# Two-layer transformer, 8 cores: counted sequences projected turned from centred weights, their squares summed on TensorE, attention sums scaled by GpSimd

## The chip, the cores and the metric

One Trainium2 chip (trn2), eight cores, one program on all of them. The time is that of the slowest core, in microseconds of the device, for one execution. Each core produces the output of its own sequence. A difference of about 0.2% (1.05 us) is what a measurement of this kernel can tell from no change.

## What is computed

Eight sequences of 512 tokens with 128 features go through two layers. Cut to what matters (`D` = 128, `H` = 16 heads of 8, `E` = 8 experts, capacity = all tokens / 8):

```python
x = x + attn0(layernorm(x))        # softmax(q k^T / sqrt(8)) v, then out @ w_proj + b_proj
x = x + moe(layernorm(x))          # logits = ln(x) @ Wr + br; the best expert by argmax;
                                   # pos = cumsum of the mask over ALL tokens of all sequences; kept if pos < C
x = x + attn1(layernorm(x))
x = x + fp4_ffn(layernorm(x))
```

The running count `pos` couples the sequences: a core has to know how many tokens of the sequences before its own chose each expert. So each core runs layer 0's attention and the routing for all eight sequences, but needs of the seven others only the chosen expert of each token.

## The kernel before

**Units.** The core's own sequence is unit 0 (`OWN`). Units 1 to 7 are the seven other sequences, called *counted*: attention of layer 0, projection, layer norm, router logits, argmax, and a tally. Unit 8 (`LAST`) is layer 1 for the own sequence and ends in the quantized feed-forward network. A unit's attention is 64 steps (`U`), one for each tile of 128 keys by 512 queries of one head. Work is written by step: `START[unit] + at` is the step of a piece, and `pieces_of(unit)` lists the pieces. Every engine walks the same steps in order and does its own share of each piece; semaphores join the engines. Nothing is scheduled at run time.

**A pair of steps on TensorE.** The scores are computed twice. First (line 1188, into `ps_s`, three buffers of two banks) for the row maxima, which VectorE takes by one reduction per pair (line 1413, `negmax`). Then, `LAG` = 26 steps later and turned (keys on partitions), with the negated maximum as a further row of the contraction (line 1184, into `ps_ring`); ScalarE exponentiates them (line 1002, `prob`). Both use half of the array's rows and are issued in turns. `ps_ring` has `RING` = 3 banks, of which a pair of turned tiles takes two. Every second pair, four matmuls with 32 output columns each (line 1204) add a block of probabilities times values into `ps_pv`. GpSimd splits the maxima into three bf16 parts (lines 661 to 671, `negsplit`), TensorE turns them (line 1227), ScalarE copies them, and a DMA puts them in place.

**Fillers.** All other matmuls are put between the pairs and share the ring of three banks: `xT`, `q`, `k`, `v`, `proj`, the second `xT`, `logits` and, in units 2 to 5, the experts' hidden layer `h` of the own sequence (lines 1326 and 1328). In what follows, one *round* is the stretch from the start of one probability block (line 1204) to the start of the next: two pairs of steps, and usually one filler.

**End of a counted unit, before.** VectorE turns the sums out of `ps_pv` (line 1452), takes the reciprocals of the row sums (line 1456), multiplies (line 1462, `oscale`, twice per unit), and turns back (line 1468, `oback`, step 98). TensorE projects in two halves at steps 104 and 108, which are steps 40 and 44 of the next unit (line 1268). VectorE adds residual and bias (line 1479), takes the statistics (lines 1432 and 1439); GpSimd makes the reciprocal deviation, centres and scales (lines 910, 912, 697, 699). TensorE transposes the result at step 128 (line 1119), ScalarE copies it, TensorE makes the logits at step 136 (line 1293), ScalarE adds the bias, VectorE turns them (line 1493) and routes from step 141 on. Only unit 7 has the shorter form: projection from centred weights `wo_c`, turned, with squares for the variance, and the deviation applied to the logits.

**What sets the order.** The step tables, quoted here as they are before:

```python
PROJECT_BESIDE = [(104, ("proj", 0)), (108, ("proj", 1))]
ROUTE_BESIDE = [(112, ("stats", 2)), (114, ("ln", 2)), (128, ("xT", 2)), (136, ("logits",)), (141, ("top",)),
                (144, ("equal",)), (146, ("rank",)), (148, ("argmax",)), (150, ("tally",))]
```

After unit 7's scores end (its step 64 is global step 512) comes a tail in which only turned tiles, probability blocks and fillers are left. There GpSimd also rounds the weights of the feed-forward network (`WEIGHTS`, lines 962 to 971), and VectorE has its share of that.

Of the kernel before, what the change touches and what calls it, by code (L numbers as in the profile page):

```python
# [6 lines left out]
P = 128  # L7
T, D = 512, 128
# [62 lines left out]
    (44, "o"), (46, "osum"), (48, "oscale"))] + [(98, ("oback",))]  # L71
# [4 lines left out]
PROJECT_BESIDE = [(104, ("proj", 0)), (108, ("proj", 1))]  # L76
# [23 lines left out]
ROUTE_BESIDE = [(112, ("stats", 2)), (114, ("ln", 2)), (128, ("xT", 2)), (136, ("logits",)), (141, ("top",)),  # L100
                (144, ("equal",)), (146, ("rank",)), (148, ("argmax",)), (150, ("tally",))]
# [49 lines left out]

def halved(kind, unit):
    return OWN < unit < LAST if kind in ("q", "k", "v") else kind == "proj" and unit < LAST - 1
# [14 lines left out]
def pieces_of(unit):  # L168
    if unit == OWN + 1:

        return sorted([(-START[unit] - 32, ("load",))] + ATTENTION + PROJECT_BESIDE + PREPARE_BESIDE[1:]
                      + ROUTE_BESIDE, key=lambda s: s[0])
# [4 lines left out]
            + ([] if unit == LAST else PROJECT_BESIDE if halved("proj", unit) else PROJECT_LAST if unit == LAST - 1 else PROJECT)  # L177
# [103 lines left out]
def layer_of(unit):  # L281
    return int(unit == LAST)
# [42 lines left out]
def logits_turned(unit):  # L325


    return OWN < unit < LAST - 1


# [47 lines left out]
def two_layers(nc, x, wq0, wk0, wv0, wp0, bp0, wr, br, w1, b1, w2, b2,  # L378
               wq1, bq1, wk1, bk1, wv1, bv1, wo1, bo1, wg, wu, wd, earlier, out):
    with ExitStack() as ctx:  # L380
# [26 lines left out]
        wr_sb = wr_wide[:, 0:E]  # L407
        br_column = sb("br_column", [P, 1])
# [52 lines left out]
        logit = logit_wide[:, :, 0:E]  # L461
        behind = sb("behind", [P, NT, E])
# [75 lines left out]
        logits_ready = sem("logits_ready")  # L538
        top_ready = sem("top_ready")
# [140 lines left out]
        def elementwise(engine, op, step, piece, unit):  # L680
# [6 lines left out]
            if kind == "ln":  # L687
# [7 lines left out]
                else:  # L695
                    engine.drain()
                    op.tensor_tensor(xc[:], norm_of(n, unit)[:], bcast(moments[:, n, :, 0], D), ALU.subtract)
                    engine.drain()
                    last = op.tensor_tensor(xn[:], xc[:], bcast(rstd[:, n, :], D), ALU.mult)  # L699
# [19 lines left out]
            if kind == "xb":  # L719
# [6 lines left out]
                if unit >= 2:  # L726

                    wait_all_copied(engine, "proj", unit - 2)
                layer = layer_of(unit)
                if unit == LAST - 1:  # L730

                    engine.wait_ge(centred[0], 3)
                    op.tensor_tensor(xb[unit % 2][:], x0[:], bcast(moments[:, 0, :, 0], D), ALU.subtract)
                    engine.drain()
                    op.tensor_tensor(xb[unit % 2][:], xb[unit % 2][:],
                                     bo_c[0][:].unsqueeze(1).to_broadcast([P, NT, D]), ALU.add).then_inc(xb_ready, 1)
# [995 lines left out]
```

## Time and profile before

| what | value |
|---|---|
| time, median of 3 runs | 524.31 us (524.28 to 525.12) |
| span of the profiled execution, slowest core (core 3) | 523.1 us |
| that execution's own time | not listed beside its span; the median lies 1.2 us above the span |
| spans of the eight cores | 520.8 to 523.1 us |
| PE, DVE, ACT, POOL busy | 90%, 86%, 68%, 37% |

PE is TensorE (PEld its weight loads), DVE VectorE, ACT ScalarE, POOL GpSimd. A matmul's end is modelled, so a busy PE is no measure of its peak; the distance between the starts of like instructions is safer, and the prediction uses that. A matmul on float32 operands shows as two records, a transpose as one.

### The profile page before, as it was taken

Reading aid. Unit: us, or ns where it says so; the run is one execution under the profiler, and the core shown is the slowest. Engines: PE = TensorE matmul, PEld = TensorE weight load, DVE = VectorE, ACT = ScalarE, POOL = GpSimd, SP = SyncE. Lnnn points to the kernel's source line nnn. Section 1 sums busy time; section 2 is a strip of 40 time slices with the busy share of each in tenths; the row PEclk is TensorE's granted clock in tenths of the full one; section 3 lists DMA queues with packets and bytes.
Section 4 is the critical chain, followed back from the end, with each engine's and each line's share of the span. In section 5 each row is a group of like instructions: output and inputs, shape, how many; then the busy total and the mean of one; then the engine's idle time right before and its main releaser. Section 6 shows DMA issues by size and latency. Waiting matters only on the chain.

```text
span 523.1 us, 9837 instructions; the slowest of 8 cores (520.8 to 523.1 us)
## 1 busy us (share of the span) xinstructions
PE 473.3 (90%) x3160; PEld 153.9 (29%) x3160; DVE 450.1 (86%) x663; ACT 355.3 (68%) x746; POOL 195.6 (37%) x351
## 2 busy tenths in 40 slices
PE   7789889997999999999999999998889966897985
PEld 3122222231332233223323222221234731121443
DVE  5698999998899999999999999999987538884386
ACT  3038788887888878887888888788777120878321
POOL 5827133714643173346307433711145033111024
PEclk9799999999999999999999999999999989799999
DMA  1423311032013103111420311031000005000000
GB/s 40 99 52 112 83 33 32 15 78 66 3 44 76 38 2 89 41 31 27 108 63 2 86 40 36 21 76 41 1 7 9 1 7 115 1 3 4 0 2 20
DMA packets 25842, 21.00 MB, mean 40 GB/s; under 512 B 8312, under 2 KB 23360, under 8 KB 25792
## 3 DMA queue, kind: packets, MB, share of 16 engines
q1 hardware_dynamic: 24832, 19.59, 16.1%
q10 hardware_dynamic: 960, 0.79, 0.7%
q8 instruction: 26, 0.43, 0.3%
q14 instruction: 24, 0.20, 0.1%
HBM read 4.43 MB, written 0.26 MB: 9 GB/s over the span
## 4 chain that ended last, share of the span: by engine, by line
PE 62%; issue 13%; DVE 11%; ACT 5%; POOLq 4%; DMA 2%; POOL 1%; DVEq 0%; SPq 0%; ACTq 0%
PE ps_pv L1204 22%; PE ps_ring L1184 19%; DVE negmax L1413 7%; ACT prob L1002 5%; PE ps_s L1188 4%; PE ps_ring L1279 4%; PE ps_ring L1326 2%; PE ps_ring L1119 2%; PE ps_ring L1288 2%; PE ps_ring L1268 1%; PE ps_s L1336 1%; DVE stats L1432 1%; PE ps_ring L1227 1%; POOLq L686 1%; PE ps_pv L1125 1%
## 5 line engine op out<-in xcount | busy, mean ns | idle before, releaser
L1413 DVE TENSOR_REDUCE negmax<-ps_s 128x2 f32<-128x1024 f32 x288 | 344.6, 1212 | 27.2 <-PE ps_s L1188 22.0
L1002 ACT ACTIVATE prob<-ps_ring 128x512 f32<-128x512 f32 x576 | 309.5, 603 | 65.5 <-PE ps_ring L1184 59.9
L1184 PE MATMUL ps_ring<-qkx 64*128 64x512 bf16 x576 | 189.0, 387 | 18.0 <-DVE negmax L1413 7.0
L1188 PE MATMUL ps_s<-qkx 64*128 64x512 bf16 x576 | 187.5, 390 | 6.0 <-DMA qkx<-parts 3.7
L1204 PE MATMUL ps_pv<-prob,vx 128*32 128x512 f32 (+1 forms) x1248 | 157.0, 579 | 3.4 <-ACT prob L1002 1.2
L1184 PEld LDWEIGHTS ps_ring<-qkx 64*128 64x128 bf16 x576 | 42.2, 93 | 184.6 <-issue 83.6
L661 POOL TENSOR_TENSOR negparts<-negmax,one 128x16 bf16<-128x16 f32 (+1 forms) x40 | 10.1, 251 | 192.5 <-DVE negmax L1413 177.7
L1125 PE MATMUL ps_pv<-zeros,identb 128*128 128x512 bf16 x125 | 37.6, 427 | 9.7 <-POOL identb L866 2.6
L1188 PEld LDWEIGHTS ps_s<-qkx 64*128 64x128 bf16 x576 | 40.4, 93 | 15.0 <-DVE negmax L1413 6.6
L1012 ACT ACTIVATE negT<-ps_ring 64x128 bf16<-64x128 bf16 (+1 forms) x38 | 10.3, 270 | 43.5 <-PE ps_ring L1227 43.5
L1204 PEld LDWEIGHTS ps_pv<-prob,vx 128*32 128x32 f32 x1248 | 25.5, 109 | 44.1 <-issue 27.8
L1452 DVE STREAM_TRANSPOSE pv_turned<-ps_pv 128x512 f32<-128x512 f32 x18 | 12.7, 707 | 12.8 <-PE ps_pv L1204 12.8
L663 POOL TENSOR_TENSOR qk_rest<-qk_f,parts 128x512 f32<-128x512 f32 x15 | 17.3, 1155 | 8.4 <-ACT qk_f L1048 6.2
L1125 PEld LDWEIGHTS ps_pv<-zeros,identb 128*128 128x128 bf16 x125 | 11.3, 103 | 28.7 <-issue 17.7
L671 POOL TENSOR_TENSOR parts<-qk_rest,parts 128x512 bf16<-128x512 f32 x15 | 17.4, 1158 | 2.5 <-issue 2.5
L912 POOL TENSOR_TENSOR rstd<-var_eps,power 128x4 f32<-128x4 f32 x16 | 16.5, 1034 | 2.4
L910 POOL TENSOR_SCALAR var_eps<-moments 128x4 f32<-128x4 f32 x16 | 3.8, 235 | 35.0 <-DVE moments L1439 34.8
L661 POOL TENSOR_TENSOR parts<-qk_f,one 128x512 bf16<-128x512 f32 x14 | 14.6, 1040 | 5.8 <-ACT prob L1002 4.6
L699 POOL TENSOR_TENSOR xn<-xc,rstd 128x512 f32<-128x512 f32 x14 | 14.5, 1039 | 2.3 <-issue 0.5
L1227 PEld LDWEIGHTS ps_ring<-identb,negparts 128*128 128x128 bf16 x38 | 3.6, 95 | 33.2 <-issue 25.8
L1279 PE MATMUL ps_ring<-xT,wk 128*128 128x256 f32 (+1 forms) x32 | 11.9, 453 | 0.7 <-issue 0.7
L1048 ACT ACTIVATE qk_f<-ps_ring 128x256 f32<-128x256 f32 x28 | 11.0, 392 | 1.6 <-PE ps_ring L1279 1.6
(254 smaller groups left out, 443.8 us busy)
## 6 DMA issues: line engine op xcount, KB each, us to landing
qkx<-parts SPq DMA_DIRECT2D x204, 64.0 KB, 2.0
x_before<-in_x SPq DMA_DIRECT2D x8, 256.0 KB, 3.2
qkx<-negT SPq DMA_DIRECT2D x72, 8.0 KB
w_sb<-in_w SPq DMA_DIRECT2D x2, 512.0 KB
qkx<-zeros SPq DMA_DIRECT2D x28, 32.0 KB, 1.9
qkx<-parts ACTq DMA_DIRECT2D x12, 64.0 KB, 2.2
raw<-in_wd SPq DMA_DIRECT2D x1, 176.0 KB, 4.1
wv<-in_wv SPq DMA_DIRECT2D x2, 64.0 KB, 3.1
```

The lines of the kernel that those rows point to most:

```text
L661: op.tensor_tensor(part(0), src, one[:].to_broadcast(list(src.shape)), ALU.mult).then_inc(done, 1)
L663: op.tensor_tensor(rest, src, part(0), ALU.subtract)
L671: op.tensor_tensor(part(2), rest, part(1), ALU.subtract).then_inc(done, 1)
L699: last = op.tensor_tensor(xn[:], xc[:], bcast(rstd[:, n, :], D), ALU.mult)
L912: gp.tensor_tensor(rstd[:, n, :], var_eps[:, n, :], power[:], ALU.pow)\
L1002: sc.activation(prob[:, b % P_RING, hh, :], ps_side[bank], ACT.Exp).then_inc(copied[bank], 1)
L1125: te.matmul(ps_pv[:], identb[:], zeros[:], start=True, stop=True)
L1184: te.matmul(ps_side[bank], kx[slot][rows, h2, P * kt:P * (kt + 1)], qx[slot][rows, h2, :], start=True, stop=True).then_inc(filled[bank], 1)
L1188: last = te.matmul(out, q, k, start=True, stop=True)
L1204: last = te.matmul(ps_pv[SQUARE * hh:SQUARE * (hh + 1), cols], window(unit % 2, kt, HG * g + hh), prob[:, b % P_RING, hh, cols], start=(g ...
L1279: te.matmul(ps[:, tokens_of(piece)], wqk[layer]["qk".index(kind)][:], xT[:, tokens_of(piece)], start=True, stop=True)\
L1413: ve.tensor_reduce(negmax[:, unit % 2, u + 1 - PAIR:u + 1], ps_s[pair_place(unit, u)][:], X, ALU.max, negate=True).then_inc(max_done, 1)
```

## The change

Units 1 to 6 take a form close to that of unit 7. `xb` is now made from the centred input `xc` (kept from the first layer norm) and the centred bias. Per half, TensorE adds the two 128x128 pieces of `xb`, turned by a product with the identity, and `wo_c` by `oT` for 256 tokens, into one bank; ScalarE copies it to `xT_routed`, which is then the centred, unnormalized activation, turned. GpSimd squares it. At step 128 TensorE makes the logits and, with a column of ones, the sums of squares in the same 32-row blocks. ScalarE copies, VectorE turns, and GpSimd makes the reciprocal deviation and applies it and the bias (`scale`). VectorE's residual additions, statistics and aggregates of these units go, and so do GpSimd's centring and scaling and TensorE's transposes. For units 0 to 6 `oscale` moves to GpSimd, and `oback` goes from step 98 to 99. Unit 0's projection is one piece at step 100 instead of two at 104 and 108. The load of the next input no longer waits for `xb`.

```diff
@@
-    (44, "o"), (46, "osum"), (48, "oscale"))] + [(98, ("oback",))]
+    (44, "o"), (46, "osum"), (48, "oscale"))] + [(99, ("oback",))]
@@
-PROJECT_BESIDE = [(104, ("proj", 0)), (108, ("proj", 1))]
+PROJECT_BESIDE = [(104, ("projT", 0)), (108, ("projT", 1))]
@@
-ROUTE_BESIDE = [(112, ("stats", 2)), (114, ("ln", 2)), (128, ("xT", 2)), (136, ("logits",)), (141, ("top",)),
-                (144, ("equal",)), (146, ("rank",)), (148, ("argmax",)), (150, ("tally",))]
+ROUTE_BESIDE = [(116, ("squares",)), (128, ("logits",)), (133, ("scale",)), (138, ("top",)),
+                (141, ("equal",)), (144, ("rank",)), (146, ("argmax",)), (148, ("tally",))]
@@
 def halved(kind, unit):
-    return OWN < unit < LAST if kind in ("q", "k", "v") else kind == "proj" and unit < LAST - 1
+    return OWN < unit < LAST if kind in ("q", "k", "v") else kind == "projT" and logits_turned(unit)
@@
+        beside = [(-2 if s[1] == ("xb",) else s[0], s[1]) for s in PREPARE_BESIDE[1:]]
+        return sorted([(-START[unit] - 32, ("load",))] + ATTENTION + PROJECT_BESIDE + beside
                       + ROUTE_BESIDE, key=lambda s: s[0])
@@
-                    op.tensor_tensor(xc[:], norm_of(n, unit)[:], bcast(moments[:, n, :, 0], D), ALU.subtract)
+
+                    less = xg if n == 2 else xc
+                    op.tensor_tensor(less[:], norm_of(n, unit)[:], bcast(moments[:, n, :, 0], D), ALU.subtract)
@@
-                if unit == LAST - 1:
+                if OWN < unit < LAST:
 
                     engine.wait_ge(centred[0], 3)
...
+                    op.tensor_tensor(xb[unit % 2][:], xc[:], bo_c[0][:].unsqueeze(1).to_broadcast([P, NT, D]),
+                                     ALU.add).then_inc(xb_ready, 1)
@@
-                            sp.wait_ge(xb_ready, unit)
+                            sp.wait_ge(xb_ready, 1)
+                            sp.wait_ge(xn_ready[0], unit)
@@
+                gp.memset(ones_wide[:], 0.0)
...
+                gp.memset(ones_wide[:, E:E + 1], 1.0)
@@
+                    if kind == "squares":
+
+                        wait_all_copied(pool, "projT", unit)
+                        gp.tensor_tensor(squares[:], xT_routed[:], xT_routed[:], ALU.mult).then_inc(squares_ready, 1)
+                    if kind == "scale":
+
+                        pool.wait_ge(logits_ready, unit)
+                        gp.tensor_scalar(var_eps[:, 2, :], logit_square, 1.0 / D, EPS, ALU.mult, ALU.add)
+                        pool.drain()
+                        gp.tensor_tensor(rstd[:, 2, :], var_eps[:, 2, :], power[:], ALU.pow).then_inc(rstd_ready[2], 1)
+                        pool.drain()
+                        gp.tensor_tensor(logit, logit, bcast(rstd[:, 2, :], E), ALU.mult)
+                        pool.drain()
+                        gp.tensor_tensor(logit, logit, br_sb[:].unsqueeze(1).to_broadcast([P, NT, E]), ALU.add)\
+                          .then_inc(logits_scaled, 1)
+                    if kind == "oscale" and unit < LAST - 1:
+                        f = piece[1]
+
+                        pool.wait_ge(rsum_ready, upto("o", unit, f))
+                        if unit > OWN:
+
+                            pool.wait_ge(oT_ready, unit)
+                        values = slice(WITH * DH * f, WITH * DH * (f + 1))
+                        gp.tensor_tensor(o_sb[:, :, values].rearrange("p b (n d) -> p b n d", n=WITH),
+                                         pv_turned[:, :, 0:WITH * DH].rearrange("p b (n d) -> p b n d", n=WITH),
+                                         bcast(rsum[:], DH), ALU.mult).then_inc(o_scaled, 1)
@@
+                    if kind == "projT" and logits_turned(unit):
+                        tokens = tokens_of(piece)
+                        wait_filled(act, piece, unit)
+                        sc.activation(xT_routed[:, tokens], ps[:, tokens], ACT.Copy).then_inc(ps_copied, 1)
@@
+                    elif kind == "projT" and logits_turned(unit):
+
+                        if unit == OWN + 1:
+                            pe.wait_ge(centred[0], 3)
+                        pe.wait_ge(xb_ready, unit + 1)
+                        pe.wait_ge(oT_ready, unit + 1)
+                        tokens = tokens_of(piece)
+                        for t in range(NT)[tiles_of(piece)]:
+                            te.matmul(ps[:, P * t:P * (t + 1)], xb[unit % 2][:, t, :], ident[:],
+                                      start=(t == tiles_of(piece).start), stop=False)
+                        te.matmul(ps[:, tokens], wo_c[0][:], oT[:, tokens], start=False, stop=True)\
+                          .then_inc(ps_filled, 1)
@@
                     if kind == "logits" and logits_turned(unit):
+
+                        wait_all_copied(pe, "projT", unit)
+                        pe.wait_ge(squares_ready, unit)
                         for t in range(NT):
-                            last = te.matmul(ps[SQUARE * t:SQUARE * (t + 1), 0:P], wr_wide[:],
-                                             xT_routed[:, P * t:P * (t + 1)], start=True, stop=True)
+                            te.matmul(ps[SQUARE * t:SQUARE * (t + 1), 0:P], wr_wide[:],
+                                      xT_routed[:, P * t:P * (t + 1)], start=True, stop=False)
+                        for t in range(NT):
+                            last = te.matmul(ps[SQUARE * t:SQUARE * (t + 1), 0:P], ones_wide[:],
+                                             squares[:, P * t:P * (t + 1)], start=False, stop=True)
@@
-                    if kind == "oscale":
+                    if kind == "oscale" and unit >= LAST - 1:
@@
-                    if kind == "proj" and unit < LAST - 1:
+                    if kind == "proj" and unit == OWN:
...
-                            dve.wait_ge(logits_ready, unit)
+                            dve.wait_ge(logits_scaled, unit)
```

Three places show how the rows move. The first is **TensorE, the half of a counted unit's projection** (step 104, the same again at 108); `ps_pv<-prob,vx` is the probability block. Before:

```order
L1204 MATMUL ps_pv<-prob,vx 32x512 x4
L1184 MATMUL ps_ring<-qkx 128x512
L1188 MATMUL ps_s<-qkx 128x512
L1184 MATMUL ps_ring<-qkx 128x512
L1188 MATMUL ps_s<-qkx 128x512
L1268 MATMUL ps_ring<-wo,oT 128x128 x2
```

And now:

```order
L1243 MATMUL ps_pv<-prob,vx 32x512 x4
L1223 MATMUL ps_ring<-qkx 128x512
L1227 MATMUL ps_s<-qkx 128x512
L1223 MATMUL ps_ring<-qkx 128x512
L1227 MATMUL ps_s<-qkx 128x512
L1298 MATMUL ps_ring<-ident,xb 128x128 x2
L1300 MATMUL ps_ring<-oT,wo_c 128x256
```

Two float32 matmuls of 128 columns became two of 128 and one of 256, in the same place.

The second is **GpSimd, from a counted unit's own end to the third quarter of the maxima of the next** (`o_sb` is `oscale`; `var_eps` to `xn` the next layer norm). Before, and then now:

```order
L699 TENSOR_TENSOR xn<-xc,rstd 128x512
L738 TENSOR_TENSOR xb<-x_before,bo 128x512
L661 TENSOR_TENSOR negparts<-negmax,one 128x2x2x4
L663 TENSOR_TENSOR negrest<-negmax,negparts 128x16
L669 TENSOR_SCALAR negparts<-negrest 128x2x2x4
L671 TENSOR_TENSOR negparts<-negrest,negparts 128x2x2x4
L910 TENSOR_SCALAR var_eps<-moments 128x4
```

```order
L740 TENSOR_TENSOR xb<-xc,bo_c 128x512
L943 TENSOR_TENSOR squares<-xT_routed 128x512
L666 TENSOR_TENSOR negparts<-negmax,one 128x2x2x4
L668 TENSOR_TENSOR negrest<-negmax,negparts 128x16
L674 TENSOR_SCALAR negparts<-negrest 128x2x2x4
L676 TENSOR_TENSOR negparts<-negrest,negparts 128x2x2x4
L963 TENSOR_TENSOR o_sb<-pv_turned,rsum 128x16x16
L947 TENSOR_SCALAR var_eps<-logit_wide 128x4
L949 TENSOR_TENSOR rstd<-var_eps,power 128x4
L951 TENSOR_TENSOR logit_wide<-logit_wide,rstd 128x4x8
L953 TENSOR_TENSOR logit_wide<-logit_wide,br_sb 128x4x8
L918 TENSOR_SCALAR var_eps<-moments 128x4
```

The layer norm of the next unit's input now stands behind `oscale` and the four instructions of `scale`.

The third is **VectorE in the tail, where its last reduction of the scores is done**; `wamax` to `wrec` are the weights' scales, for which GpSimd waits. Before, and then now:

```order
L1462 TENSOR_TENSOR o_sb<-pv_turned,rsum 128x16x16
L1378 TENSOR_REDUCE wamax<-raw 128x72
L1381 TENSOR_SCALAR wscale<-wamax 128x72
L1392 RECIPROCAL wrec<-wscale 128x72
L1385 TENSOR_SCALAR wrec<-wrec 128x72
L1576 TENSOR_SCALAR routed<-ps_s,gate 128x128
L1493 STREAM_TRANSPOSE logit_wide<-logitT 128x128
```

```order
L1547 STREAM_TRANSPOSE logit_wide<-logitT 128x128
L1519 TENSOR_TENSOR o_sb<-pv_turned,rsum 128x16x16
L1435 TENSOR_REDUCE wamax<-raw 128x72
L1438 TENSOR_SCALAR wscale<-wamax 128x72
L1449 RECIPROCAL wrec<-wscale 128x72
L1442 TENSOR_SCALAR wrec<-wrec 128x72
L1630 TENSOR_SCALAR routed<-ps_s,gate 128x128
L1569 TENSOR_REDUCE top<-logit_wide 128x4
```

The turn of unit 6's logits went ahead of the weights' scales.

## Rows read from the trace of the kernel before

**Rows 1.** Page, part 1: busy us, share of the span, instructions.
```profile
PE 473.3 (90%) x3160; PEld 153.9 (29%) x3160; DVE 450.1 (86%) x663; ACT 355.3 (68%) x746; POOL 195.6 (37%) x351
```
**Rows 2.** Windows of core 3: start:end, us, busy us (instructions) by engine, granted clock, DMA.
```profile
185.00:330.00 145.00, 143.21 (x975) 42.85 (x975) 138.08 (x199) 120.21 (x252) 64.64 (x113) 1.00 0.21 47
330.00:386.00 56.00, 50.32 (x363) 12.35 (x361) 54.55 (x77) 45.68 (x91) 14.70 (x31) 1.00 0.15 33
```
**Rows 3.** Waits of PE over the span: waiting group, releaser: us, times, longest.
```profile
PE ps_ring L1184 <- DVE negmax L1413: 7.0, 12, 1.1
```
**Rows 4.** Timeline of PE, a round with a projection half: start, us, instruction, times.
```profile
185.32 1.07 PE L1204 MATMUL ps_pv<-prob,vx 128*32 128x512 f32 x8
...
186.85 0.71 PE L1268 MATMUL ps_ring<-wo,oT 128*128 128x128 f32 x4
187.50 0.39 PE L1184 MATMUL ps_ring<-qkx 64*128 64x512 bf16 x1
...
188.20 1.07 PE L1204 MATMUL ps_pv<-prob,vx 128*32 128x512 f32 x8
```
**Rows 5.** The same, a round without filler, and a logits filler with its wait.
```profile
304.56 1.06 PE L1204 MATMUL ps_pv<-prob,vx 128*32 128x512 f32 x8
...
307.12 1.07 PE L1204 MATMUL ps_pv<-prob,vx 128*32 128x512 f32 x8
...
210.22 0.43 PE L1293 MATMUL ps_ring<-xT_routed,wr_wide 128*32 128x128 f32 x8
210.85 0.37 PE L1184 MATMUL ps_ring<-qkx 64*128 64x512 bf16 x1 [0.20 <-ACT prob L1002]
```
**Rows 6.** The same, an expert filler and the pair behind it.
```profile
192.61 0.70 PE L1326 MATMUL ps_ring<-xgT,w_sb 128*128 128x256 f32 x2
193.35 0.39 PE L1184 MATMUL ps_ring<-qkx 64*128 64x512 bf16 x1
193.96 1.06 PE L1204 MATMUL ps_pv<-prob,vx 128*32 128x512 f32 x8
```
**Rows 7.** The same, a round with two fillers in one place.
```profile
135.04 1.06 PE L1204 MATMUL ps_pv<-prob,vx 128*32 128x512 f32 x8
136.74 0.66 PE L1119 MATMUL ps_ring<-ident,xg 128*128 128x128 f32 x4
137.91 0.39 PE L1184 MATMUL ps_ring<-qkx 64*128 64x512 bf16 x1
138.57 0.64 PE L1204 MATMUL ps_pv<-prob,vx 128*32 128x512 f32 x4
```
**Rows 8.** Timeline of PE in the tail: float32 matmuls back to back.
```profile
408.65 1.16 PE L1248 MATMUL ps_s<-wo_c,oT 128*128 128x128 f32 x8 [0.49 <-DVE oT L1468]
409.64 1.02 PE L1252 MATMUL ps_s<-oT,wo_c 128*128 128x512 f32 x2
```
**Rows 9.** Groups by form, DVE: group, times, busy us, mean ns, idle before.
```profile
L1462 DVE TENSOR_TENSOR o_sb<-pv_turned,rsum 128x256 f32<-128x256 f32 x18 | 7.4, 410 | 0.1
L1432 DVE BATCH_NORM_STATS2 stats<-x_after 128x6 f32<-128x128 f32 x24 | 5.2, 277 | 0.0
```
**Rows 10.** Timeline of PE: the first and last of ten waits for maxima.
```profile
63.76 0.39 PE L1184 MATMUL ps_ring<-qkx 64*128 64x512 bf16 x1 [0.68 <-DVE negmax L1413]
...
381.93 0.37 PE L1184 MATMUL ps_ring<-qkx 64*128 64x512 bf16 x1 [0.56 <-DVE negmax L1413]
```
**Rows 11.** Groups by form, POOL.
```profile
L699 POOL TENSOR_TENSOR xn<-xc,rstd 128x512 f32<-128x512 f32 x14 | 14.5, 1039 | 2.3 <-issue 0.5
L912 POOL TENSOR_TENSOR rstd<-var_eps,power 128x4 f32<-128x4 f32 x16 | 16.5, 1034 | 2.4
```
**Rows 12.** Timeline of DVE: the turn back to `oT`, and the tail.
```profile
182.32 0.70 DVE L1468 STREAM_TRANSPOSE oT<-o_sb 128x512 f32<-128x512 f32 x1
...
397.37 2.63 DVE L1530 TENSOR_TENSOR rank<-equal,behind 128x32 f32<-128x32 f32 x1
406.28 0.72 DVE L1452 STREAM_TRANSPOSE pv_turned<-ps_pv 128x512 f32<-128x512 f32 x1 [0.46 <-PE ps_pv L1204]
```

More of the change, by code:

```diff
@@ L149, with logits_turned @@
 }
+def logits_turned(unit):
+    return OWN < unit < LAST - 1
 def halved(kind, unit):
-    return OWN < unit < LAST if kind in ("q", "k", "v") else kind == "proj" and unit < LAST - 1
+    return OWN < unit < LAST if kind in ("q", "k", "v") else kind == "projT" and logits_turned(unit)
 def parts_of(kind, unit):
@@ L176, in pieces_of @@
     return ((ATTENTION_LAST if unit == LAST else ATTENTION)
-            + ([] if unit == LAST else PROJECT_BESIDE if halved("proj", unit) else PROJECT_LAST if unit == LAST - 1 else PROJECT)
+            + ([] if unit == LAST else PROJECT_BESIDE if logits_turned(unit) else PROJECT_LAST if unit == LAST - 1 else PROJECT)
             + (PREPARE_LAST + GATED if unit == LAST else PREPARE if unit == OWN else beside)
@@ L696, in elementwise @@
                     engine.drain()
-                    op.tensor_tensor(xc[:], norm_of(n, unit)[:], bcast(moments[:, n, :, 0], D), ALU.subtract)
+                    less = xg if n == 2 else xc
+                    op.tensor_tensor(less[:], norm_of(n, unit)[:], bcast(moments[:, n, :, 0], D), ALU.subtract)
                     engine.drain()
-                    last = op.tensor_tensor(xn[:], xc[:], bcast(rstd[:, n, :], D), ALU.mult)
+                    last = op.tensor_tensor(xn[:], less[:], bcast(rstd[:, n, :], D), ALU.mult)
                 last.then_inc(xn_ready[n], 1)
@@ L726, in elementwise @@
                 if unit >= 2:
-                    wait_all_copied(engine, "proj", unit - 2)
+                    wait_all_copied(engine, "projT" if logits_turned(unit - 2) else "proj", unit - 2)
                 layer = layer_of(unit)
-                if unit == LAST - 1:
+                if OWN < unit < LAST:
                     engine.wait_ge(centred[0], 3)
[L733 to L736, printed above, removed]
+                    op.tensor_tensor(xb[unit % 2][:], xc[:], bo_c[0][:].unsqueeze(1).to_broadcast([P, NT, D]),
+                                     ALU.add).then_inc(xb_ready, 1)
                     return
@@ L1062, in _ @@
                             act.wait_ge(logits_ready, unit - 1)
-                        sc.activation(logitT[:], ps[:, 0:P], ACT.Identity, bias=br_column[:]).then_inc(ps_copied, 1)
+                        sc.activation(logitT[:], ps[:, 0:P], ACT.Copy).then_inc(ps_copied, 1)
                     if kind == "expl":
@@ L1111, in wait_side_free @@
                     pe.wait_ge(max_done, done)
-                source = (("xT", layer_of(unit)) if piece[0] in ("q", "k", "v") else
+                source = (None if piece == ("logits",) and logits_turned(unit) else
+                          ("xT", layer_of(unit)) if piece[0] in ("q", "k", "v") else
                           ("projT",) if (piece, unit) == (("logits",), LAST - 1) else SOURCE.get(piece))
@@ L1472, in _ @@
                         ve.tensor_copy(xT_routed[:], ps_side[bank][:]).then_inc(copied[bank], 1)
-                    if kind == "proj" and unit < LAST - 1:
+                    if kind == "proj" and unit == OWN:
                         wait_filled(dve, piece, unit)
                         dve.wait_ge(xb_ready, unit + 1)
-                        after = x1_own if unit == OWN else x1
-                        ts = tiles_of(piece)
-                        ve.tensor_tensor(after[:, ts, :], ps[:].rearrange("p (t d) -> p t d", t=NT)[:, ts, :],
-                                         xb[slot][:, ts, :], ALU.add)\
+                        ve.tensor_tensor(x1_own[:], ps[:].rearrange("p (t d) -> p t d", t=NT), xb[slot][:], ALU.add)\
                           .then_inc(ps_copied, 1)
```

7 lines of the change are left out of this document (4 added, 3 removed).

## The prediction

> **What bounds the kernel now.** The span is 523.1 us on the slowest core; the median of the runs, 524.31, lies 1.2 above it. The sum below is made against the span, and 1.2 is added at the end. I read the page's busy shares first: TensorE 90%, VectorE 86% [rows 1]. That does not say which of the two gives way, so I cut the span into stretches. From 185 to 330 TensorE is busy 143.2 of 145 us and VectorE 138.1; from 330 to 386 it is the other way round, 50.3 against 54.6 of 56 [rows 2]. Then the waits: on the whole span TensorE's turned matmuls wait 7.0 us for VectorE's maxima, in 12 waits [rows 3], and none of the twelve lies between 137 and 330.
>
> The unit of account is the round, from one probability block to the next. Its length hardly varies. With a projection half in it, it takes 188.20 - 185.32 = 2.88 us [rows 4]. Without a filler it takes 307.12 - 304.56 = 2.56 [rows 5]. A turn of the split maxima ahead of it adds 0.17: 136.74 - 135.04 = 1.70 up to the filler [rows 7], against 186.85 - 185.32 = 1.53 [rows 4]. The reader is to see that the filler costs less than it lasts: the projection half holds the engine from 186.85 to 187.50, 0.65 us [rows 4], and the round is 0.32 longer. The reason stands behind a short filler, the old logits: 0.43 us, and then a wait of 0.20 for ScalarE's exponential [rows 5], because the next pair needs the banks that the last pair filled. The experts' filler, from 192.61 to 193.35, is 0.74 long, with 0.61 from there to the block [rows 6], and its round is 2.88 as well. So a filler up to about 0.74 us costs a round 0.32, and what is longer adds its whole excess. The dearest sample is a round with two fillers in one place, 136.74 to 137.91, 1.17 us: it takes 138.57 - 135.04 = 3.53, or 3.36 without the turn [rows 7].
>
> From 137 to 286 every round has a filler, and each stands at this floor. There VectorE's work is hidden, and only TensorE's fillers count.
>
> **The change, part by part.**
>
> *Projection halves* (12: two in each of units 1 to 6). Two float32 matmuls of 128 columns become two of 128 and one of 256, so twice the columns. The old two hold TensorE 0.65 us [rows 4]. Four of 128 columns, back to back, run from 408.65 to 409.64, 0.99 us [rows 8], which is the lower bound of the new filler; the two fillers of rows 7, four transposes and 256 columns, took 1.17, the upper bound. I take 1.08. The round is then 1.53 up to the filler, 1.08, and 0.64 for the second pair (0.61 behind the filler of rows 6, 0.66 behind that of rows 7): 3.25 instead of 2.88. That is 12 x 0.37 = **+4.4**. By 0.99 with 0.61 behind it, it is 12 x 0.25 = 3.0; by 1.17 with 0.66, 12 x 0.48 = 5.8.
>
> The Trainium skill ("FP8 and Floating Point Precision", section "TensorE Precision Notes") says that a true FP32 product takes four passes through the array. At the full clock that is 0.85 us for the 512 columns of a new half. By that alone the round would be 3.02, and this term 1.7 instead of 4.4. The trace agrees for one instruction of 512 columns, which took 1.02 modelled in two records [rows 8], but adds weight loads where there are several.
>
> *Transposes and logits* (units 1 to 5 inside the loop). Before there are two fillers, the transposes of `xn` and the logits, in two rounds of 2.88. Now the logits stand with the squares' sums in the first, and the second is empty: 5 x -0.32 = **-1.6**. The new filler is 0.43 [rows 5] and about as much again less what overlaps, 0.7 to 0.86, at the edge of what is free: 5 x 0.04 = **+0.2** (0 to 0.6). Unit 6's lies in the tail, below.
>
> *Unit 0's projection.* Two halves become one piece in a round that already has a `k` half. Filler 0.99 + about 0.45, so the round grows by some 0.8; two later rounds lose their filler, -0.64. **+0.2** (0 to +1.0 if `oT` comes late there, since it stands one pair of steps nearer).
>
> *VectorE.* Per counted unit it loses two `oscale` of 0.41 and four statistics of 0.28 [rows 9], and two additions with as many elements as `oscale`: 2.8 us, and the aggregates. Between 137 and 286 that is worth nothing: TensorE hides it and still would. Elsewhere it shortens rounds that wait for the maxima. The ten waits in the loop, 0.68 at 63.76 the first and 0.56 at 381.93 the last [rows 10], hold less than they seem to: I compared their rounds with 2.56, 2.88 and the 0.17 and found 3.2 us too much, the rest being time in which ScalarE would have been waited for anyway. Most of it near 61 to 68 and 118 us comes from work that stays (centring the weights, unit 0's routing, statistics of the next input). I take half, **-1.5** (0 to -3.2).
>
> *GpSimd.* Statistics' power, centring and scaling go, 1.03 + 2 x 1.04 per unit, and the squares and the new power cost 1.04 + 1.03 [rows 11]. `oscale` has half the elements of such an instruction, so 0.5 to 1.04, and I take 0.6. `scale` is the power and three small ones, with their gaps 2.2. In all it is some 1.3 us more per unit on an engine that is 37% busy [rows 1]. Behind `scale` stand the layer norm of the next input and then a split of the maxima; `scale` starts around step 5, both take about 6 us, and the split is due at step 15, some 7 us on. I cost this at nothing; without that cover each microsecond late would be one of TensorE's. `oscale` stands behind a split on GpSimd, which takes 1.3 us, and VectorE's `oback` behind it: `oT` comes about 1.3 us later. Before it starts to be turned at 182.32 [rows 12] and is wanted at 186.85 [rows 4]; 0.7 us of work and 1.3 later leave over 2 us. Nothing. The Trainium skill ("GPSIMD Engine Reference", section "4.1 Engine selection") puts GpSimd about two times slower than VectorE on two inputs, which makes `oscale` 0.82 instead of 0.6 and the sum the same, since two microseconds cover it.
>
> *ScalarE.* Copies of 2 x 256 for one of 512, and the bias goes. Below 0.2 us a unit, behind exponentials. Nothing.
>
> *Tail.* TensorE loses the transposes and adds the sums of squares: about -0.5, and some of the wait for VectorE's last reduction. VectorE turns unit 6's logits before the weights' scales, and waits there for TensorE and ScalarE, so the scales, GpSimd's rounding and VectorE's small operations come 1 to 2 us later. Before, VectorE had 0.46 us to spare at the last block [rows 12]. I take **0** (-1.0 to +1.5).
>
> Sum: 4.4 - 1.6 + 0.2 + 0.2 - 1.5 + 0 = +1.7, so 523.1 + 1.7 = 524.8 of span and **526.0** us.
>
> **The rivals.**
>
> A. *VectorE is the bound, and TensorE's floor only its shadow.* Then all 7.0 us of waits [rows 3] come back, not my 1.5: 1.7 + 1.5 - 7.0 = -3.8, **520.5** us. For it: VectorE is the busier one from 330 to 386 [rows 2], and loses over 5% of its work per unit. Against it: the middle of the kernel has no wait for VectorE at all, and rounds with such waits are mostly no longer than others. It decides if rounds without filler fall below 2.56. Chance 0.15.
>
> B. *The parts cancel.* The halves come at their lower bound (3.0) and VectorE's relief a little above my half: 3.0 - 1.6 + 0.2 + 0.2 - 1.8 = 0, **524.3** us. Chance 0.21.
>
> C. *GpSimd is late.* If `scale` and the layer norm push the split of the maxima or the transposes of `xn` late by a microsecond in each of five units, that is 5 more, **531** us. For it: GpSimd's order is fixed and `scale` waits for a turn on VectorE. Against it: the slack above. Chance 0.08.
>
> D. *The tail pays.* In the tail `rank`, an operation on 32 elements, took 2.63 us [rows 12], as long as GpSimd's instruction beside it. If GpSimd's rounding starts 1 to 2 us later, VectorE's `mask` behind it does so too, and the last block's sums wait: +1.3, **527.3** us. The Trainium skill ("GPSIMD Engine Reference", section "8. Key points") says that GpSimd shares its SBUF interfaces with VectorE where VectorE has two SBUF inputs, and the 2.63 us agree with it. Chance 0.10.
>
> **How the numbers follow.** My forecast, 525.4 to 527.0, has 0.46. Faster by over 0.2% (below 523.26; 0.2% is about what a measurement of this kernel can tell from no change) is A: 0.15. Within 0.2% is B: 0.21. Slower is the forecast, C and D: 0.64. The range leaves out C (0.08) and the lower two thirds of A (0.10). Its ends: 522.5 is the forecast with the halves at 3.0 and the relief at its bound of 3.2, which gives 522.9, and a little of A; 529.0 is the halves at 5.8, the logits at +0.6 and the tail at +1.5, which gives 529.3.
>
> **What would show it.** In the profile after, rounds with a projection half should start 3.2 to 3.3 us apart, those with logits and squares 2.9 to 3.0, the round at the old logits' place 2.56. VectorE should be busy near 80% and wait more for TensorE's scores; TensorE's waits for the maxima should fall from 7.0 to 2 to 4 us. GpSimd should have its splits at the same steps. I am wrong if rounds with a half stay below 3.1, if filler-free rounds fall below 2.5, or if TensorE waits for GpSimd's `negparts` or `xn` in each unit.

## The result and the profile after

The changed kernel takes 528.93 us (median of 7 runs, 527.41 to 530.19), beside 524.85 for the kernel before on the same chip. The ratio is 1.0072, with a 95% interval of 1.0054 to 1.0091: slower by some 3.8 us. The forecast of 526.0 had the sign, and about half the size (+1.7 us); 528.93 lies just inside the upper end of its range, 529.0. The profiled execution took 527.78 us, its slowest core 525.8; the mean span of the eight cores went from 521.6 to 524.2, by 2.6 us.

The page's busy times and two windows (core 5; columns as in [rows 1, 2]):

```profile
PE 473.4 (90%) x3208; PEld 154.1 (29%) x3208; DVE 437.7 (83%) x588; ACT 355.3 (68%) x752; POOL 197.5 (38%) x372
```
```profile
185.00:330.00 145.00, 142.61 (x996) 42.53 (x995) 131.37 (x161) 120.05 (x255) 65.27 (x121) 1.00 0.20 47
330.00:386.00 56.00, 51.66 (x371) 13.42 (x371) 51.07 (x54) 45.33 (x93) 12.67 (x32) 1.00 0.14 33
```

VectorE lost 12.4 us of work, and TensorE's busy time did not move. From 330 to 386 VectorE is no longer the busier one.

PE's timeline, a round with a projection half and the start of the next:

```profile
185.47 1.06 PE L1243 MATMUL ps_pv<-prob,vx 128*32 128x512 f32 x8
...
187.00 0.71 PE L1298 MATMUL ps_ring<-ident,xb 128*128 128x128 f32 x4
187.55 0.60 PE L1300 MATMUL ps_ring<-oT,wo_c 128*128 128x256 f32 x2
188.08 0.39 PE L1223 MATMUL ps_ring<-qkx 64*128 64x512 bf16 x1
...
191.76 1.06 PE L1243 MATMUL ps_pv<-prob,vx 128*32 128x512 f32 x8
```

The filler lasts 188.08 - 187.00 = 1.08 us, the estimate; between 185.47 and 191.76 stand two rounds with a half, 3.145 each. Unit 0's projection, in one piece beside a `k` half:

```profile
86.27 1.06 PE L1243 MATMUL ps_pv<-prob,vx 128*32 128x512 f32 x8
...
88.40 1.13 PE L1319 MATMUL ps_ring<-wo,oT 128*128 128x128 f32 x8 [0.36 <-DVE oT L1525]
89.37 0.60 PE L1330 MATMUL ps_ring<-xT,wk 128*128 128x256 f32 x2
...
90.63 0.64 PE L1243 MATMUL ps_pv<-prob,vx 128*32 128x512 f32 x4
```

This round takes 4.36 us and waits 0.36 for `oT`. At 342 stands a wait that the profile before does not have there, ahead of unit 7's first pair, and behind it a round's filler of logits and squares:

```profile
342.53 1.06 PE L1243 MATMUL ps_pv<-prob,vx 128*32 128x512 f32 x8
344.06 0.39 PE L1223 MATMUL ps_ring<-qkx 64*128 64x512 bf16 x1 [0.46 <-DMA qkx<-zeros]
...
344.59 0.42 PE L1347 MATMUL ps_ring<-xT_routed,wr_wide 128*32 128x128 f32 x8
344.83 0.40 PE L1350 MATMUL ps_ring<-squares,ones_wide 128*32 128x128 f32 x8
345.22 0.37 PE L1223 MATMUL ps_ring<-qkx 64*128 64x512 bf16 x1
...
345.94 1.07 PE L1243 MATMUL ps_pv<-prob,vx 128*32 128x512 f32 x8
```

Logits and squares hold the engine for 0.63 us; where nothing waits, as from 203.45 to 206.33, their round is 2.88. PE's waits on the slowest core:

```profile
PE ps_ring L1223 <- DVE negmax L1470: 6.0, 13, 1.2
...
PE ps_ring L1223 <- DMA qkx<-negT: 2.6, 3, 1.5
```

The first answers to [rows 3]: 7.0 us became 6.0 (on the medians of the eight cores 7.2 became 5.6). The second was 2.4, with a longest wait of 1.1. In the groups by form, GpSimd's share of the move:

```profile
L963 POOL TENSOR_TENSOR o_sb<-pv_turned,rsum 128x256 f32<-128x256 f32 x14 | 8.8, 631 | 0.0
```

To see where the time went I cut each core's timeline at four places: the first probability block, the end of layer 0's score pairs (step 512), layer 1's first scores and first block, and the end of its attention (the matmul that opens the projection with `xbc`). Medians of the cores, us:

| kernel | layer 0's loop | last pairs to layer 1's scores | to its first block | layer 1's attention | its longest round (all cores) |
|---|---|---|---|---|---|
| before | 348.32 | 46.2 | 15.6 | 39.1 | 4.71 to 5.06 |
| after | 349.97 | 45.9 | 15.7 | 40.1 | 5.39 to 5.99 |

The loop pays 1.65 and layer 1's attention 1.0, though the change touches nothing in layer 1. Its longest round (medians 4.80 and 5.50) waits for SP's last transfer of the split maxima (`negT`).

Inside the loop both kernels have the same rounds in the same order, and the medians of most differ by 0.03 us at most. These are the ones that changed (medians of the cores, us):

| rounds | before | after | in all |
|---|---|---|---|
| the twelve with a projection half | 2.88 | 3.15 | +3.2 |
| the five at the old logits' place | 2.88 | 2.56 (four), 2.73 (one) | -1.4 |
| unit 0's projection and the two behind it | 3.04, 2.88, 2.88 | 4.36, 2.56, 2.56 | +0.7 |
| the start of unit 7, with the wait for `zeros` | 2.88 | 3.42 (3.18 to 3.95) | +0.5 |
| nine others, seven of which wait for VectorE's maxima before | 2.62 to 3.19 | 2.56 to 2.88 | -1.4 (the seven: -1.1) |

They add up to the loop's 1.6. The largest gain of the last row, PE's timeline before (core 3):

```profile
365.45 1.07 PE L1204 MATMUL ps_pv<-prob,vx 128*32 128x512 f32 x8
...
368.10 0.39 PE L1184 MATMUL ps_ring<-qkx 64*128 64x512 bf16 x1 [0.82 <-DVE negmax L1413]
368.64 1.07 PE L1204 MATMUL ps_pv<-prob,vx 128*32 128x512 f32 x8
```

This round is 3.19 before and 2.72 after, on every core.

Some cores of three experiments (e1, e2, e4) ran disturbed; their stretches are medians of the other cores, and e2 and e4 have no ratio.

### The profile page after: what moved, and what is told of

Read it like the earlier page. It is cut to its first block, busy times and chain, and to the rows that moved or that the text cites. A ratio compares the mean times of both kernels' runs of the same rounds, so it can differ in the third digit from the quotient of the medians.

```text
span 525.8 us, 9879 instructions; the slowest of 8 cores (522.1 to 525.8 us)
## 1 busy us (share of the span) xinstructions
PE 473.4 (90%) x3208; PEld 154.1 (29%) x3208; DVE 437.7 (83%) x588; ACT 355.3 (68%) x752; POOL 197.5 (38%) x372
## 4 chain that ended last, share of the span: by engine, by line
PE 57%; issue 15%; DVE 12%; ACT 5%; POOLq 5%; DMA 2%; POOL 1%; SPq 1%; DVEq 0%; ACTq 0%
PE ps_pv L1243 21%; PE ps_ring L1223 16%; DVE negmax L1470 5%; ACT prob L1036 5%; PE ps_s L1227 5%; PE ps_ring L1330 4%; PE ps_ring L1383 2%; PE ps_ring L1298 1%; PE ps_ring L1339 1%; PE ps_ring L1158 1%; SPq L843 1%; PE ps_ring L1266 1%; PE ps_ring L1300 1%; POOLq L691 1%; DVE stats L1489 1%
## 5 line engine op out<-in xcount | busy, mean ns | idle before, releaser
L1223 PE MATMUL ps_ring<-qkx 64*128 64x512 bf16 x576 | 187.1, 389 | 17.4 <-ACT prob L1036 6.4
L1227 PE MATMUL ps_s<-qkx 64*128 64x512 bf16 x576 | 184.6, 389 | 6.2 <-DMA qkx<-parts 3.5
L666 POOL TENSOR_TENSOR negparts<-negmax,one 128x16 bf16<-128x16 f32 (+1 forms) x40 | 8.5, 212 | 199.9 <-DVE negmax L1470 181.0
L1164 PE MATMUL ps_pv<-zeros,identb 128*128 128x512 bf16 x125 | 36.5, 417 | 9.7 <-POOL identb L872 2.6
L740 POOL TENSOR_TENSOR xb<-xc,bo_c 128x512 f32<-128x512 f32 x7 | 8.9, 1276 | 9.9 <-DVE bo_c L1655 8.5
L1330 PE MATMUL ps_ring<-xT,wq 128*128 128x256 f32 (+1 forms) x32 | 11.8, 451 | 0.8 <-ACT xT L1068 0.7
L1068 ACT ACTIVATE xT<-ps_ring 128x512 f32<-128x512 f32 x9 | 5.4, 601 | 9.1 <-PE ps_ring L1158 9.1
```

What stands on the lines that cost most here:

```text
L666: op.tensor_tensor(part(0), src, one[:].to_broadcast(list(src.shape)), ALU.mult).then_inc(done, 1)
L1164: te.matmul(ps_pv[:], identb[:], zeros[:], start=True, stop=True)
L1223: te.matmul(ps_side[bank], kx[slot][rows, h2, P * kt:P * (kt + 1)], qx[slot][rows, h2, :], start=True, stop=True).then_inc(filled[bank], 1)
L1227: last = te.matmul(out, q, k, start=True, stop=True)
L1330: te.matmul(ps[:, tokens_of(piece)], wqk[layer]["qk".index(kind)][:], xT[:, tokens_of(piece)], start=True, stop=True)\
```

## Experiments

**The identity's matmuls left out (e3_no_identity).**

```diff
-                        for t in range(NT)[tiles_of(piece)]:
-                            te.matmul(ps[:, P * t:P * (t + 1)], xb[unit % 2][:, t, :], ident[:],
-                                      start=(t == tiles_of(piece).start), stop=False)
-                        te.matmul(ps[:, tokens], wo_c[0][:], oT[:, tokens], start=False, stop=True)\
+                        te.matmul(ps[:, tokens], wo_c[0][:], oT[:, tokens], start=True, stop=True)\
```

> The change without the matmuls with the identity that add the centred input to the turned projection in units 1 to 6: the logits of these units leave out the input. Theory: the filler falls from 1.08 to about 0.45 us, under what a round hides, so the twelve rounds go from 3.15 to 2.88 and the kernel is 12 x 0.27 = 3.2 us faster than the change, about 525.7, close to the kernel before. Rival (the extra time is in layer 1 or in the clock, not in the fillers): rounds shorten and the time stays within 1 us of the change.

Rounds with a half take 2.88, the loop 347.0 (2.95 less than after), and the ratio to before is 1.0005 (0.9982 to 1.0028). The twelve rounds give back their whole 3.2. Some of it is lost again in a round near 289 us, which takes 3.05 instead of 2.72 because GpSimd's split of the maxima is now late; e4 below shows the same.

**The input turned in TensorE's transposing mode (e4_transposed_xb).** The same sum, and nothing left out:

```diff
                             te.matmul(ps[:, P * t:P * (t + 1)], xb[unit % 2][:, t, :], ident[:],
-                                      start=(t == tiles_of(piece).start), stop=False)
+                                      start=(t == tiles_of(piece).start), stop=False, is_transpose=True)
```

> The change, but the centred input goes into the turned projection by TensorE's transposing mode (one pass each) instead of a float32 product with the identity, and the projection is summed onto it. Theory: each of the two transposes takes about 0.15 us instead of 0.25 to 0.3, the filler falls from 1.08 to 0.75 to 0.85, the twelve rounds from 3.15 to 2.88 to 2.95, so 2.4 to 3.2 us less than the change. Rival (weight loads set the filler, not passes): rounds of 3.1 and no more than 0.6 us less.

PE's timeline on core 2, from the filler to the next block:

```profile
186.34 0.44 PE L1298 MATMUL ps_ring<-ident,xb 128*128 128x128 f32 x2
186.62 0.60 PE L1300 MATMUL ps_ring<-oT,wo_c 128*128 128x256 f32 x2
187.15 0.39 PE L1223 MATMUL ps_ring<-qkx 64*128 64x512 bf16 x1
...
187.69 1.06 PE L1243 MATMUL ps_pv<-prob,vx 128*32 128x512 f32 x8
```

Two tiles leave two records instead of four, the filler falls from 1.08 to 0.81, and the round is back at 2.88. The loop takes 347.1, 2.9 less than after, inside the theory's 2.4 to 3.2: the whole price of the halves' rounds was the mode of the identity's product. The faster rounds bring out one new wait, on all undisturbed cores, here on core 2:

```profile
287.64 0.22 PE L1266 MATMUL ps_ring<-identb,negparts 128*128 128x128 bf16 x1 [0.28 <-POOL negparts L676]
```

**Unit 0's projection in halves (e1_own_halves).** Only the schedule and the addition's tiles change:

```diff
+PROJECT_OWN = [(104, ("proj", 0)), (108, ("proj", 1))]
...
-PROJECT_LAST if unit == LAST - 1 else PROJECT)
+PROJECT_LAST if unit == LAST - 1 else PROJECT_OWN)
```

> The change, but with unit 0's projection in two halves at steps 104 and 108, as in the kernel before. Theory (each round pays for its own excess over the floor): the round of 4.36 us and the two of 2.56 behind it become one of about 3.2 to 3.3 (k half), and two of 2.88 to 3.1, so 0.5 to 0.7 us less than the change, 528.3 instead of 528.9. Rival (what unit 0 loses is caught up by the wait for VectorE's or the routing's work behind it): no difference, 528.9.

The loop takes 348.97, 1.0 less than after. The theory had 0.5 to 0.7, and the rounds bear it out: the three rounds are back at 3.04, 2.88 and 2.88, which is 0.7 of it. The other 0.3 comes at the start of unit 7, where the wait for `zeros` is smaller or missing. The ratio, 1.0063 (1.0027 to 1.0100), is too wide to tell.

**The scaling of the sums, both ways (e2_oscale_vector, e11_before_oscale).** The first takes this part out of the change, the second puts it alone into the kernel before:

```diff
-                    if kind == "oscale" and unit < LAST - 1:
+                    if kind == "oscale" and unit < OWN:
...
-                    if kind == "oscale" and unit >= LAST - 1:
+                    if kind == "oscale":
```

> The change, but the scaling of the attention sums stays on VectorE, and the turn back at step 98 as before. Theory (what the move relieves is worth little, since TensorE's fillers hide VectorE's work in the middle): 0 to +0.8 us against the change, VectorE's busy time up by 12 x 0.41 = 4.9 us, rounds in units 1 to 5 the same. Rival 1 (VectorE's time is the bound at the edges): +2 us or more. Rival 2 (GpSimd with two inputs from SBUF slows VectorE beside it, or comes late): 1 us or more less than the change.

> The kernel before with one part of the change alone: GpSimd scales the turned attention sums in units 0 to 6, and they are turned back one step later. Theory (it takes 12 to 14 x 0.41 us from VectorE, of which the middle hides all): the stretch from the first probability block to step 512 stays within 0.3 us of 348.3, and the time within 0.5 us of before. Rival 1 (VectorE bounds the edges): 1 us or more faster. Rival 2 (two-input GpSimd work slows VectorE beside it): 0.5 us or more slower.

In the changed kernel the loop is 349.97 with it and without it, so there it is worth nothing in sum. The rounds show a gain and a loss of the same size, not work that was hidden. With GpSimd's `oscale` the rounds near 67 us and the round shown above at 365.45 are 0.7 shorter, by their waits for the maxima. The same move, with `oback` a step later, makes `oT` late for unit 0's projection: its round takes 4.36 instead of 4.04. The start of unit 7 is 0.4 longer with it (median of the four undisturbed cores in e2), with the wait for `zeros`; why is open. (The stretch between the layers was 1.7 us longer in e2, in a part whose code it leaves alone; I did not pursue that.) In the kernel before it shortens the loop to 347.55, by 0.8 us, more than the 0.3 of the theory and less than either rival, and TensorE's waits for the maxima are 5.3 us in 9. The ratio is 0.999 (0.9976 to 1.0005): no difference that can be told. It is the same rounds as in the change that get shorter, by 0.8; the round near 289 us gets 0.2 longer, with a wait of 0.3 for GpSimd's split.

**Layer 1's longer round.** Eight cores of eight were longer in the same round, by 0.7 us in the median. The DMA view of core 0, four microseconds around the transfer of `negT` (its issue is the last row), before and after:

```profile
## 3 DMA queue, kind: packets, MB, share of 16 engines
q1 hardware_dynamic: 40, 0.01, 1.0%
issues: line engine op xcount, KB each, median us to landing
qkx<-negT SPq DMA_DIRECT2D x1, 8.0 KB
```
```profile
q1 hardware_dynamic: 40, 0.01, 1.0%
q14 instruction: 1, 0.01, 0.6%
issues: line engine op xcount, KB each, median us to landing
qkx<-negT SPq DMA_DIRECT2D x1, 8.0 KB
```

After, one packet that fetches instructions lies beside the 40 of the transfer. From issue to the scores that wait for it 1.73 us pass before, and 2.42 after. Before, then after:

```profile
477.96 0.58 SPq L849 DMA_DIRECT2D qkx<-negT  x1
...
479.69 0.99 PE L1184 MATMUL ps_ring<-qkx 64*128 64x512 bf16 x3 [0.69 <-DMA qkx<-negT]
```
```profile
478.22 0.58 SPq L855 DMA_DIRECT2D qkx<-negT  x1
...
480.64 0.60 PE L1223 MATMUL ps_ring<-qkx 64*128 64x512 bf16 x3 [1.38 <-DMA qkx<-negT]
```

The two go together on every core of all fourteen profiles. Where a packet of queue q14 that fetches instructions (8192 bytes) starts 1.2 to 1.6 us after the issue, the scores come 2.42 to 2.75 us after it (ten profiles, after among them). Where there is none, they come after 1.73 to 1.83 us (before, e6, e10, e11).

The change altered the length of every engine's stream (in the built programs SP 578 to 585 instructions, VectorE 783 to 689, ScalarE 959 to 965, GpSimd 733 to 759, TensorE 2775 to 2788). Whose fetch is it? I first took it for SP's.

```diff
-                            sp.wait_ge(xb_ready, 1)
+                            if unit == OWN + 1:
+                                sp.wait_ge(xb_ready, 1)
                             sp.wait_ge(xn_ready[0], unit)
```

> The change, but SP waits for the first centred input once and not again ahead of each load of an input: six redundant waits fewer in SP's instruction stream, the same order and the same data. The change added seven. Theory (the fetch of SP's own instructions moved onto its last transfer of the maxima and onto the rows of unit 7): in layer 1 the long round with the wait for `negT` goes back from 5.4 to 6.0 to 4.7 to 5.1 us, no fetch packet of the queue q14 lies beside that transfer, the wait for `zeros` at the start of unit 7 goes, and the kernel is 0.7 to 1.3 us faster than the change, 527.6 to 528.2. Rival (the fetch is another engine's, or the transfer is longer for another reason): that round stays at 5.4 or more, no difference.

And the opposite, in the kernel before, `sp.wait_ge(xb_ready, 1)` ahead of the wait of each load:

> The kernel before, with seven redundant waits on SP (a second wait for the first centred input ahead of each load), nothing else. Theory: layer 1's long round goes from 4.7 to 5.1 up to 5.4 to 6.0, unit 7 starts with a wait for `zeros` of 0.2 to 0.9, and the kernel is 0.7 to 1.3 us slower than before, ratio 1.0013 to 1.0025. Rival (fetch of another engine): as before, ratio 1.000.

Both expectations failed. e5 keeps rounds of 5.45 to 5.96 with its stream at 579, and e6 keeps 4.71 to 4.80 with 585. Their ratios are 1.0060 (1.0035 to 1.0084) and 1.0003 (0.9985 to 1.0020). SP is out. Then VectorE, with a redundant `dve.wait_ge(x_loaded, 16)` ahead of some steps:

> As e8_combined_rows_early, with sixteen redundant waits (one ahead of each of 16 steps of unit 7) in VectorE's instruction stream. SP's stream has been ruled out as the owner of the fetch beside the last transfer of the maxima in layer 1. Theory (the fetch is VectorE's, whose stream the change made 94 instructions shorter; where the profile after has a fetch at 479, VectorE stands 128 instructions behind where the profile before has one at 498): the fetch comes earlier, layer 1's long round goes from 5.4 to 5.8 back to 4.7 to 5.1 us, and the kernel is 0.5 to 1.0 us faster than e8_combined_rows_early, ratio to before about 0.994 to 0.995. Rival (GpSimd's or ScalarE's stream): the round stays at 5.4 or more.

> The kernel before with 34 redundant waits in VectorE's stream, one ahead of each of 34 steps of unit 6, which puts VectorE in layer 1 at the same place of a block of 128 instructions as in the change. Theory: the long round of layer 1 goes from 4.7 to 5.1 up to 5.4 to 6.0 us on all cores, the kernel is 0.5 to 1.0 us slower, ratio 1.001 to 1.002. Rival: 4.7 to 5.1 as before.

Failed again: 5.40 to 5.64 and 4.70 to 4.84. Some of the waits joined the instruction behind them, so e9's stream grew by 9 and e10's by 25, not by 16 and 34; e10 alone proves nothing. But e9 and e2, whose VectorE streams are 9 longer and 14 longer than those of e8 and after, both keep the long round. GpSimd is out by e2 and e11: with 733 instructions as before e2 has it (5.40 to 5.76), with 759 as after e11 does not (4.70 to 4.80). TensorE's stream was not varied by itself, but e3's is 2764 instructions, shorter than that of before, and e3 has the long round. ScalarE was left:

```diff
             for step in STEPS:
+                if 400 <= step < 409:
+                    act.wait_ge(placed[0], 1)
                 at = turned_at(step)
```

> The kernel before with redundant waits ahead of nine steps of unit 6 in ScalarE's stream, of which six stand as instructions of their own: its stream is then 965 instructions long, as the change's, instead of 959. SP's and VectorE's streams have been ruled out by earlier runs, GpSimd's too (as long as before's in e2_oscale_vector, as the change's in e11_before_oscale). Theory (the fetch beside the last transfer of the maxima is ScalarE's): the long round of layer 1 goes from 4.7 to 5.1 up to 5.4 to 6.0 us on all cores, 0.5 to 1.0 us slower than before. Rival (no stream alone moves it): 4.7 to 5.1, no difference.

It came as the theory says. The round takes 5.48 to 5.91 us on all eight cores. Core 0, PE's timeline and the DMA view:

```profile
478.96 0.39 PE L1186 MATMUL ps_ring<-qkx 64*128 64x512 bf16 x1 [0.53 <-ACT prob L1004]
481.06 0.69 PE L1186 MATMUL ps_ring<-qkx 64*128 64x512 bf16 x3 [1.72 <-DMA qkx<-negT]
```
```profile
DMA packets 41, 0.02 MB, mean 4 GB/s; under 512 B 40, under 2 KB 40, under 8 KB 40
```

Six idle instructions in ScalarE's stream, which no engine waits for, moved 0.8 us of wait into a transfer that SP issues. The stretch between the layers went from 28.10 to 27.85 us as well, the change's 27.88. The whole kernel: 1.0010 (0.9991 to 1.0029), which cannot tell 0.5 us from nothing; the round can, and the mean span of the cores over twelve executions is 522.8 us, against 521.9 over seventeen of before.

**Together (e7_combined, e8_combined_rows_early).** The edits of e1, e4 and e5; e8 also sends the rows of unit 7's group 0 at -13 instead of -11.

> The change with three things together: the centred input by TensorE's transposing mode, unit 0's projection in halves, and SP's single wait. Theory: 3.0 (halves) + 0.7 to 1.0 (unit 0) + 0.7 to 1.3 (SP) less than the change, so 523.6 to 524.5, and against the kernel before 0.4 to 1.3 us less, ratio 0.9975 to 0.9992. Rival (the parts share one slack): 525 or more.

> As e7_combined, with SP sending group 0 of unit 7's rows two steps earlier. Theory: if a wait for `zeros` is left at the start of unit 7, it goes, at most 0.3 us less than e7_combined; rival: none is left, no difference.

e7 is 0.9974 of before (0.9956 to 0.9992), with a loop of 346.0: the 1.0 of e1 and the 2.9 of e4 add up to it. It also has the late split near 289 us. e8 is 0.9959 (0.9941 to 0.9977), 523.15 us beside 524.81, its loop 346.0 too; so both are faster than either given kernel, and between them nothing can be told. The wait for `zeros` at unit 7's start shows on one core in e7 and none in e8. e9, the same as e8 but for VectorE's idle waits, has 0.9966 (0.9948 to 0.9984). All of them still have layer 1's long round; a version with ScalarE's stream shifted as well was not tried.

## Why the prediction was half right

- **Projection halves, +4.4.** The mechanism was right: the round grows by what the filler is longer than 0.74. The filler was 1.08 as estimated, the size was off by the pair behind it: 0.54 us (188.08 to 188.62), where I took 0.64 from rows behind shorter and longer fillers [rows 6, 7]. Round 3.145, not 3.25; 12 x 0.265 = 3.2, near the lower bound. Taking the excess away gives back 2.9 of the loop (e3, e4), as some returns in the late split.
- **Transposes' and logits' places, -1.6, and +0.2 for the squares.** The first came nearly as computed: four filler-free rounds of 2.56, as from 209.37 to 211.93, and one of 2.73, which waits for the maxima; -1.4 in all. The second was 0: eight matmuls of each kind overlap to 0.63 us, under what is free.
- **Unit 0's projection, +0.2: mis-sized.** It cost 0.7, inside my range: the round grew by 1.3 (3.04 to 4.36) and not by 0.8, and the two behind it gave back 0.64, as computed. I named the condition, `oT` late, as the dear case, and did not take it; TensorE waits 0.36 for it, and the round is 0.3 shorter where it is in time (e2). The filler itself, 88.40 to 89.90, is 1.50 where I had about 1.44.
- **VectorE's relief, -1.5.** The size held: the nine rounds give 1.4, of which 1.1 in rounds that waited for the maxima. About half of it is `oscale`'s (0.7, the difference between e2 and after in these rounds). Taking the larger share of the 7.0 us of waits as not to be had was right, though they fell only to 6.0 and not to the 2 to 4 that I had named as a sign. A, the rival that gives all of them back, is refuted: no filler-free round fell below 2.56.
- **GpSimd, ScalarE, nothing.** GpSimd's `oscale` is 0.63 (0.6 estimated), and in the changed kernel no unit waits for its splits in a new place, so C is out. The slack was thin, though: once the halves are cheaper (e3, e4), one split is 0.3 late. And GpSimd's `oscale` is what made `oT` late for unit 0, above. The stage-by-stage price of ScalarE was right too, and here the step failed all the same: "nothing" held for its work and not for its instructions.
- **Tail, 0.** The tail is 0.15 shorter (18.13 to 17.98); D did not happen.
- **What the sum did not have: layer 1 and the start of unit 7.** I let layer 1 stand at zero because the change does not touch it. It pays 0.7 in one round (medians 4.80 and 5.50), seen on all cores, by a fetch of instructions beside SP's transfer; e12 shows that ScalarE's longer stream is enough to put it there. Unit 7's rows are 0.2 to 1.0 late on all eight cores, which costs 0.5. Why is open: e5 still has that wait with SP's stream within one instruction of before's, e12 has none with ScalarE's as in the change, e7 has it on one core, so it hangs on small shifts of order that I have not separated.
- **The sum.** In the loop the terms gave +1.7 and the measured loop +1.6 to 1.65. That agreement is partly luck: the halves were 1.2 too dear and the squares 0.2, and against them stand 0.5 for unit 0, 0.5 for the `zeros` that the sum did not have, and 0.2 at the old logits' place. The rest of the 3.8 us is not in the loop, as far as these two profiles show.
- **What stays open.** The median over whole runs moved by 3.8 us (2.8 to 4.8), the mean span of the two profiled executions by 2.6. The changed kernel's is one of its shorter executions: over all seven executions of the changed kernel the mean span is 525.0, over the five comparable ones of before that ran beside e1 to e4 it is 521.7, so 3.3 us. In which stretch the other 0.7 lies, the two profiles can't say. They do show one stretch that varies: from the end of layer 1's attention to the end, before has 33.5 to 33.6 us on all cores, and after has 34.45, 34.53 and 35.14 on cores 2, 3 and 5, of which core 5 is the slowest. Single cores of six experiments have it too, none in e12, e7 and e8. Its cause is open. The round at layer 1's start also varies (2.55 to 3.70), but in both kernels.

## What to carry to other kernels

Price a filler by what it holds beyond the time that the round hides, and find the form that stays below it: here the same sum in transposing mode gave back 2.9 us, and with unit 0's halves a loss of 0.7% became a gain of 0.3 to 0.4%. When an edit seems worth nothing, compare round by round before calling it hidden: with `oscale` moved, three rounds got 0.7 us shorter and two others as much longer. And when a stretch that no edit touches changes on every core alike, look in the DMA view for packets of kind instruction beside its transfers, before looking for a cause in the data.

## What was not expected of the hardware

- An instruction fetch beside a small transfer: 8.0 KB in 40 packets took 1.73 us from issue to the waiting matmul without one, 2.42 with one (core 0 of before and after). Six more instructions on ScalarE did it in a kernel that was otherwise unchanged.
- A transposing product can be the start of a float32 accumulation and be summed onto. Two tiles of 128 columns and one product of 256 hold TensorE for 0.81 us that way and 1.08 through a float32 product with the identity.
